# Attention in a two-layer kernel: key tiles 0 and 1 of a half are mixed at unit 5 of the half instead of unit 4

## The chip, the cores and the metric

The kernel runs on one core of a Trainium2 chip. The metric is the device time of one execution in microseconds (us), as the median of three runs. The engines are TensorE (PE in the profile, its weight loads PEld), VectorE (DVE), ScalarE (ACT), GpSimd (POOL) and the queue of SyncE (SP), which issues most of the transfers.

## The reference, cut to what matters

Two layers are computed on x of 4 batches, 1024 tokens and 512 channels: a retention layer, a gated FFN with fp8-rounded weights, an attention layer with LoRA weights, and a ternary FFN, each with a residual and a layer norm. The change is in the attention layer:

```python
q = _split(lora_linear(x, Wq, bq, Bq, Aq))      # 16 heads of 32
k = _split(lora_linear(x, Wk, bk, Bk, Ak))
v = _split(lora_linear(x, Wv, bv, Bv, Av))
scores = jnp.einsum('bhqd,bhkd->bhqk', q, k) * SCALE
attn = jax.nn.softmax(scores, axis=-1)
out = jnp.einsum('bhqk,bhkd->bhqd', attn, v)
return lora_linear(out, Wo, bo, Bo, Ao)
```

## The kernel before

`attention_phase` works in 16 steps. Step n is one batch b = n // 4 and one group g = n % 4 of four heads. Batch 0 is written out, batches 1 and 2 are one loop body, batch 3 is written out. A step has two halves of 512 queries and a half has 16 units, so a step has 32 units e. Every engine has its own instruction list, written unit by unit in the same order, and they meet only through semaphores.

In a unit TensorE makes two score tiles of 128 keys by 512 queries (`score`, L2107) and ScalarE takes their exponential (`exp`, L1846). The score bank of a head pair is used again in the next unit, so the next unit's first score waits for this unit's exponential. Two units complete one key tile kt of four heads. The rest of a unit is, in the order in which TensorE issues it:

- **maxima for the next step**: 32 tiles of two matmuls (`max_scores`, L2090) in a step, from unit 3, 4 or 5 to unit 27. Most even units have one, most odd units two. VectorE reduces each (`row_maximum`, L1944). There are two banks, so tile t waits for the reduction of tile t-2.
- **fills**: accumulations of 12 matmuls into one single bank, `fill_ps`. "q" is a tile of queries or keys for step n+2 (`project`, L2056, taken by ScalarE in `qk_scaled`, then `qk_high`, and GpSimd in `qk_low`, L1752, then stored and stacked by SP through DRAM). "v" is a tile of values for this or the next batch (`values`, L2066, taken by VectorE in `keep_v`, L1920). "o" is a tile of the output projection of the batch before (`output`, L2075, taken by VectorE in `add_skip`, L1928, with statistics behind it, L1931). A new fill waits in `wait_taken` until the one before has been taken out of the bank.
- **mixing**: `weigh` (L2120) multiplies one key tile's probabilities with v, into `mix_ps`. `MIX_UNITS` says at which unit of a half which key tiles are mixed. It comes last in its unit. Tile 7 is mixed in the first unit of the next half. Key tile 0 waits for `z_made`, that is for `make_z` (L1976) of the half before.

VectorE's order in a unit is: sums turned (unit 2, L1955), `invert` and `make_z` (unit 3 of a half), then the unit's maxima, then the copies of the fills that end in the unit. GpSimd adds up probabilities of key tiles 0 to 5 (L1742, L1746: ten instructions in a half) in units 2 to 11, with the `qk_low` of a fill that ended in unit e-1 behind the sum of unit e.

Which matmuls of which fill stand in which unit is found by `fill_plan` when the kernel is built. It gives each unit a load: 2 for its scores, 2 for a maximum, 4.4 for each key tile mixed there, and more in units 0, 1 and 15 of a half. It then looks for the lowest level at which all fills end in time, and pours the fills into what is left below that level:

```python
for e in range(UNITS):
    at = e % HALF_UNITS
    load[e] += 4.4 * len(MIX_UNITS.get(at, ())) + {0: 8.8, 1: 5.0, HALF_UNITS - 1: 5.0}.get(at, 0.0)
...
spare = min(spare, 3.0) + max(level - load[e], 0.0)
...
if e < first or (done == 0 and spare + to_come < 0.6 * rest):
    continue
now = rest if e == limit else min(rest, int(spare + 0.5))
```

In an even unit the unit's fills all stand ahead of the mixing in one slot; in an odd unit half of them stand in a first slot and half in a second, behind the second maximum. The plan depends on b and g, and all engines follow it.

Of the kernel before, what the change touches and what calls it, by code (L numbers as in the profile page):

```python
# [1398 lines left out]
def attention_phase(nc, x_in, x_out, ident, ones, w_hi, w_lo, bias_cols, biases, inverse, exp_scale, out_scale, x_tok, turned,  # L1399
# [30 lines left out]
    STORES = 3 * 16  # L1430
    M_FIRST, M_END = (3, 4, 5, 4), 28
    R_UNIT = 29
    MIX_UNITS = {4: (0, 1), 6: (2,), 8: (3,), 10: (4,), 12: (5,), 14: (6,)}
    TURN_UNITS = {1: (0, 1, 2, 3), 2: (4, 5), 3: (6, 7)}
    PRODUCTS = 3 * KT
    SQUARE = 32
# [7 lines left out]
    def max_tiles(g, e):  # L1444

        units = range(M_FIRST[g], M_END)
        odd = [u for u in units if u % 2]
        twice = MAXES - len(units)
        double = {odd[i * len(odd) // twice] for i in range(twice)}
        counts = [(u in units) + (u in double) for u in range(UNITS)]  # L1450
        return range(sum(counts[:e]), sum(counts[:e + 1]))
# [5 lines left out]
    def fill_plan(b, g):  # L1457
# [28 lines left out]
# [3 lines that stand above are left out]
            load[e] += 2.0 * len(max_tiles(g, e)) if steps_next else 0.0  # L1489
# [59 lines left out]
    with ExitStack() as stack:  # L1549
# [488 lines left out]
        def _(pe):  # L2038
# [72 lines left out]
            def weigh(b, n, g, half, kt):  # L2111

                pe.wait_ge(exp_made, n * SCORES + PAIR * (half * HALF_UNITS + 2 * (kt + 1)))
                if g == 0 and half == 0:
                    pe.wait_ge(v_made, b * TILES + kt + 1)
                if kt == 0:

                    need(pe, z_made, n * HALVES + half)
                for j in range(G_HEADS):
                    last = nc.tensor.matmul(mix_ps[j * HEAD:(j + 1) * HEAD, :],  # L2120
                                            v[:, kt, (G_HEADS * g + j) * HEAD:(G_HEADS * g + j + 1) * HEAD],
                                            probs[:, kt % RING, j], start=(kt == 0), stop=(kt == KEY_TILES - 1))
                last.then_inc(weighed, 1)
# [65 lines left out]
            def body(b):  # L2189

                taken = (b, 0, -1, "r", 0) if is_first(b) else (b, 0, b * GROUPS - 1, "v", 5)
                for g in range(GROUPS):
                    n = b * GROUPS + g
                    plan = fill_plan(b, g)
                    for e in range(UNITS):
# [18 lines left out]
                        half, at = e // HALF_UNITS, e % HALF_UNITS  # L2214
                        for kt in MIX_UNITS.get(at, ()):
                            weigh(b, n, g, half, kt)
# [130 lines left out]
```

## Time and profile before

| what | value |
|---|---|
| median of 3 runs | 2856.48 us (2853.91 to 2859.05) |
| the profiled execution's own time | 2856.47 us |
| its span in the trace | 2854.7 us |
| mean granted TensorE clock | 0.971 |
| attention's steps in the trace | 1075 to 2334 us |

The span is what the trace shows of the program; 1.8 us lie outside it. A step is 67 to 89 us long, a unit 1.2 to 5 us.

### The profile page before, as it was taken

The numbers are of one execution on the slowest core, as the hardware profiler recorded it, in microseconds if no ns is written. First come the engines' busy times: TensorE is split into PE (matmuls) and PEld (weight loads), VectorE is DVE, ScalarE is ACT, GpSimd is POOL, SyncE is SP. The second block draws the span as 40 slices with busy tenths as digits, with TensorE's granted clock in tenths as the row PEclk, the third lists the DMA queues.
The fourth block names the chain that finished last, engine by engine and source line by source line (L and its number), as shares of the span: only waits on it lengthen the run. The fifth ranks groups of instructions, "written<-read, shape, count | busy, mean of one in ns | idle before, by whom it ended". The sixth has DMA issues, their size and how long they took to land. (4 is left out here: it accounts for less than half of the span.)

```text
span 2854.7 us, 36493 instructions
## 1 busy us (share of the span) xinstructions
PE 2648.9 (93%) x13043; PEld 1254.1 (44%) x13043; DVE 1588.3 (56%) x2110; ACT 1129.5 (40%) x1838; POOL 959.3 (34%) x544
## 2 busy tenths in 40 slices
PE   7999979999999699999999999998998878999998
PEld 6888855555555422232333223232322224444443
DVE  4788855444467655665566556665555522444343
ACT  2323222222222215665546645566555632222221
POOL 0000000000000116777666767568766760000000
PEclk9999989999999879999999999999999998999999
DMA  5133352100013120212122210213111201001100
GB/s 159 59 137 107 121 195 100 33 30 30 29 60 123 67 89 12 74 46 85 31 67 75 75 46 23 82 45 97 23 60 56 109 1 45 30 30 44 44 30 30
DMA packets 102448, 185.56 MB, mean 65 GB/s; under 512 B 12688, under 2 KB 25104, under 8 KB 101520
## 3 DMA queue, kind: packets, MB, share of 16 engines
q1 hardware_dynamic: 98736, 178.69, 19.1%
q10 hardware_dynamic: 3552, 4.79, 0.5%
q8 instruction: 93, 1.52, 0.2%
q14 instruction: 67, 0.55, 0.1%
HBM read 113.86 MB, written 69.34 MB: 64 GB/s over the span
## 5 line engine op out<-in xcount | busy, mean ns | idle before, releaser
L1846 ACT ACTIVATE att_probs<-att_score_ps,att_exp_scale 128x512 f32<-128x512 f32 x1024 | 644.6, 684 | 478.8 <-PE att_score_ps L2107 466.1
L1944 DVE TENSOR_REDUCE att_row_max<-att_max_ps 128x1 f32<-128x1024 f32 x512 | 608.9, 1219 | 288.3 <-PE att_max_ps L2090 287.2
L1746 POOL TENSOR_TENSOR att_prob_sums<-att_prob_sums,att_probs 128x1024 f32<-128x1024 f32 x256 | 598.9, 2356 | 50.5 <-ACT att_probs L1846 49.0
L2107 PE MATMUL att_score_ps<-att_queries,att_keys 98*128 98x512 f16 x1024 | 328.1, 389 | 54.1 <-ACT att_probs L1846 41.0
L1146 POOL TENSOR_TENSOR ffn_var_eps<-ffn_moments,ffn_eps 128x4 f32<-128x4 f32 x16 | 5.2, 325 | 1015.4 <-DVE ffn_moments L1252 1015.4
L2090 PE MATMUL att_max_ps<-att_keys,att_queries 96*128 96x512 f16 x1024 | 313.0, 395 | 25.1 <-DVE att_row_max L1944 13.7
L2120 PE MATMUL att_mix_ps<-att_probs,att_v 128*32 128x512 f32 x2048 | 270.9, 613 | 2.1 <-DVE att_z L1976 2.0
L2107 PEld LDWEIGHTS att_score_ps<-att_queries,att_keys 98*128 98x128 f16 x1024 | 80.7, 98 | 382.7 <-ACT att_probs L1846 236.7
L1742 POOL TENSOR_TENSOR att_prob_sums<-att_probs 128x1024 f32<-128x1024 f32 x64 | 149.9, 2356 | 294.0 <-ACT att_probs L1846 294.0
L1179 ACT ACTIVATE small<-ffn_gate_ps,gate_scale 128x512 f32<-128x512 f32 x96 | 66.0, 688 | 397.9 <-PE ffn_up_ps L1353 394.9
L1286 DVE TENSOR_TENSOR ffn_products<-ffn_up_ps,ffn_products 128x512 f32<-128x512 f32 x88 | 60.7, 690 | 260.5 <-ACT ffn_products L1179 260.5
L1289 DVE SCALAR_TENSOR_TENSOR small<-ffn_up_ps,up_scale,small 128x512 f32<-128x512 f32 x96 | 71.9, 749 | 220.8 <-ACT small L1179 220.2
L1179 ACT ACTIVATE ffn_products<-ffn_gate_ps 128x512 f32<-128x512 f32 x88 | 52.5, 597 | 348.8 <-PE ffn_up_ps L1353 348.8
L2056 PE MATMUL att_fill_ps<-turned,kept 128*128 128x512 f16 x672 | 176.4, 379 | 10.3 <-DVE att_sums_turned L1955 10.3
L1353 PE MATMUL ffn_gate_ps<-turned,w_gate_up 128*128 128x512 f16 x768 | 182.2, 380 | 1.4 <-DVE turned L1206 1.4
L1353 PE MATMUL ffn_up_ps<-turned,w_gate_up 128*128 128x512 f16 x768 | 181.4, 379 | 0.0
L1353 PE MATMUL ffn_gate_ps<-ffn_splits,kept 128*128 128x512 f16 x704 | 168.0, 382 | 1.4 <-DVE ffn_splits L1206 1.4
L2090 PEld LDWEIGHTS att_max_ps<-att_keys,att_queries 96*128 96x128 f16 x1024 | 94.4, 99 | 170.2 <-DVE att_row_max L1944 58.3
L1353 PE MATMUL ffn_up_ps<-ffn_splits,kept 128*128 128x512 f16 x704 | 166.4, 379 | 0.0
L1365 PE MATMUL ffn_down_ps<-w_down,ffn_hid_hi 128*128 128x512 f32 x384 | 166.3, 433 | 0.0
L1365 PE MATMUL ffn_down_ps<-w_down,ffn_hid_lo 128*128 128x512 f32 x384 | 151.7, 395 | 0.0
L1365 PE MATMUL ffn_down_ps<-turned,ffn_hid_hi 128*128 128x512 f16 x352 | 133.4, 379 | 0.0
(218 smaller groups left out, 3817.5 us busy)
## 6 DMA issues: line engine op xcount, KB each, us to landing
rows<-after_stage SPq DMA_DIRECT2D x24, 1024.0 KB, 8.5
att_query_rows<-small SPq DMA_DIRECT2D x48, 256.0 KB
att_key_rows<-small SPq DMA_DIRECT2D x48, 256.0 KB
att_queries<-att_query_rows SPq DMA_DIRECT2D x32, 384.0 KB, 4.8
att_keys<-att_key_rows SPq DMA_DIRECT2D x32, 384.0 KB, 6.3
ret_x_tok<-in_L_attn_x SPq DMA_DIRECT2D x8, 1024.0 KB, 5.4
after_stage<-kept SPq DMA_DIRECT2D x8, 1024.0 KB, 4.4
after_stage<-ffn_total SPq DMA_DIRECT2D x8, 1024.0 KB, 5.2
```

Of the source, the lines that this page charges most:

```text
L1179: nc.scalar.activation(gated[:, (u * HT + j) % 2], gate_ps[:, tile_slot(last and u == 1, u, j)], gate_function, scale=scale).then_inc(gate ...
L1289: nc.vector.scalar_tensor_tensor(out=hidden[:, m], in0=up_ps[:, up_slot], scalar=up_scale[:, j:j + 1], in1=gated[:, m], op0=ALU.mult, op1= ...
L1353: last = nc.tensor.matmul(bank[:, tile_slot(final, u, j)], weight[:, k, j * P:(j + 1) * P], part[:, u, k], start=(k == 0 and part is x_hi) ...
L1365: last = nc.tensor.matmul(down_ps[:, t], part[:, j % RING, t * P:(t + 1) * P], w_down[:, j], start=(j == 0 and part is hid_hi), stop=(j == ...
L1742: nc.gpsimd.tensor_tensor(sums, probs[:, 0, heads], probs[:, 1, heads], ALU.add).then_inc(pooled, 1)
L1746: nc.gpsimd.tensor_tensor(sums, sums, probs[:, kt % RING, heads], ALU.add).then_inc(pooled, 1)
L1846: nc.scalar.activation(probs[:, kt % RING, PAIR * pair + i], score_ps[:, i], ACT.Exp, scale=exp_scale[:, 0:1]).then_inc(exp_made, 1)
L1944: nc.vector.tensor_reduce(row_max[:, t:t + 1], max_ps[:, t % 2], AX.XY, ALU.max, negate=True).then_inc(maxed, 1)
L2056: last = nc.tensor.matmul(bank, w_parts[a][:, which, k, group * P:(group + 1) * P], x_parts[c][:, k, half * CHUNK:(half + 1) * CHUNK], sta ...
L2090: last = nc.tensor.matmul(max_ps[:, t % 2, kh], queries[0:3 * HEAD, parity, j, qt * P:(qt + 1) * P], keys[0:3 * HEAD, parity, j, kh * CHUN ...
L2107: nc.tensor.matmul(score_ps[:, i], keys[:, g % 2, j, kt * P:(kt + 1) * P], queries[:, g % 2, j, half * CHUNK:(half + 1) * CHUNK], start=Tr ...
L2120: last = nc.tensor.matmul(mix_ps[j * HEAD:(j + 1) * HEAD, :], v[:, kt, (G_HEADS * g + j) * HEAD:(G_HEADS * g + j + 1) * HEAD], probs[:, kt ...
```

## The change

The key tiles 0 and 1 are mixed at unit 5 of a half instead of unit 4. The ring of four probability buffers is unchanged.

```diff
     M_FIRST, M_END = (3, 4, 5, 4), 28
     R_UNIT = 29
-    MIX_UNITS = {4: (0, 1), 6: (2,), 8: (3,), 10: (4,), 12: (5,), 14: (6,)}
+    MIX_UNITS = {5: (0, 1), 6: (2,), 8: (3,), 10: (4,), 12: (5,), 14: (6,)}
     TURN_UNITS = {1: (0, 1, 2, 3), 2: (4, 5), 3: (6, 7)}
```

`fill_plan` reads `MIX_UNITS` too. The load of units 4 and 20 falls by 8.8 and that of units 5 and 21 rises by 8.8, and the fills are placed anew. The lists below give the matmuls of each fill in each unit, worked out from the code above; "25:0+1" is nothing in the first slot of unit 25 and one matmul in the second.

```
batches 1 to 3, g = 0, before   v6 3:3+3 5:3+3; v7 6:4 7:4+4; q0 8:3 9:3+3 10:3; ... q3 18:6 19:3+3;
                                o0 20:2 21:3+3 22:4; o1 23:4+4 24:3 25:0+1; o2 26:7 27:2+3; o3 28:12
                       after    v6 3:3+3 4:6; v7 5:1+1 6:3 7:3+4; q0 8:4 9:3+3 10:2; ... q3 18:6 19:3+3;
                                o0 20:9 22:3; o1 23:4+4 24:4; o2 25:3+3 26:3 27:1+2; o3 28:12
batches 1 to 3, g = 1, before   o4 3:5+5 5:1+1; o5 6:7 7:2+3; o6 8:4 9:4+4; ... q1 18:6 19:3+3; q2 21:4+4 22:3 23:0+1
                       after    o4 3:5+5 4:2; o5 5:1+2 6:4 7:2+3; o6 8:4 9:4+4; ... q1 18:6 19:3+3; q2 20:8 22:3 23:0+1
batches 0 to 2, g = 2, before   q0 4:3 5:2+2 6:1 7:2+2; q1 8:1 9:2+2 10:2 11:2+3; q2 18:9 19:1+2; q3 20:3 21:1+2 22:2 23:2+2
                       after    q0 4:10 6:1 7:0+1; q1 8:4 9:1+2 10:1 11:2+2; q2 18:8 19:2+2; q3 20:7 22:1 23:2+2
batches 0 to 2, g = 3, before   q0 3:5+6 5:0+1; q1 6:7 7:2+3; q2 8:6 9:3+3; q3 10:6 11:3+3;
                                v0 21:6+6; v1 22:4 23:3+3 24:2; v2 25:4+5 26:3; v3 27:4+5 28:3; v4 29:6+6; v5 30:12
                       after    q0 3:6+6; q1 4:11 6:1; q2 7:6+6; q3 8:6 9:3+3;
                                v0 21:2+3 22:6 23:0+1; v1 24:9 25:1+2; v2 26:9 27:1+2; v3 28:12; v4 29:6+6; v5 30:12
batch 0, g = 1,        before   q0 3:3+4 5:2+2 6:1; q1 7:1+2 ... 11:1+1; q2 18:8 19:2+2; q3 21:2+3 22:1 23:1+2 24:1 25:1+1
                       after    q0 3:3+4 4:5; q1 5:0+1 ... 10:1; q2 11:1+2 12:1 13:1+2 14:5; q3 18:2 19:1+2 20:5 22:1 23:0+1
```

Batch 0, g = 0 is placed much as before, and step 14 (batch 3, g = 2) has no fills. In step 15 the fills start at unit 23 in both. The planner's level for g = 3 is 12.5 before and 14.5 after, for g = 0 in the middle batches 12.0 and 11.8, for g = 1 11.9 and 11.9, for g = 2 9.8 and 9.4.

## Rows read from the trace of the kernel before

**Rows 1.** The page, part 1: busy time and share of each engine.

```profile
PE 2648.9 (93%) x13043; PEld 1254.1 (44%) x13043; DVE 1588.3 (56%) x2110; ACT 1129.5 (40%) x1838; POOL 959.3 (34%) x544
```

**Rows 2.** Attention's stretch: length, busy PE, PEld, DVE, ACT, POOL, then PEclk.

```profile
1075.40:2334.40 1259.00, 1155.70 (x6215) 367.71 (x6219) 726.13 (x777) 735.42 (x1206) 889.28 (x451) 0.98 0.19 57
```

**Rows 3.** The waits of PE in attention: us in total, times, longest us.

```profile
PE att_score_ps L2107 <- ACT att_probs L1846: 41.0, 99, 1.5
PE att_fill_ps L2075 <- DVE rows L1928: 10.7, 12, 1.2
...
PE att_max_ps L2090 <- DVE att_row_max L1944: 9.8, 22, 1.9
PE att_max_ps L2090 <- DMA att_keys<-att_key_rows: 6.3, 4, 4.0
...
PE att_mix_ps L2120 <- DVE att_z L1976: 2.0, 4, 0.8
```

**Rows 4.** The timeline, step 7 (g = 3): units 20, 21 and the start of 22.

```profile
1663.65 0.60 PE L2107 MATMUL att_score_ps<-att_queries,att_keys 98*128 98x512 f16 x2
...
1664.86 3.48 DVE L1944 TENSOR_REDUCE att_row_max<-att_max_ps 128x1 f32<-128x1024 f32 x3
...
1666.13 0.61 PE L2090 MATMUL att_max_ps<-att_keys,att_queries 96*128 96x512 f16 x2 [1.88 <-DVE att_row_max L1944]
...
1666.67 1.92 PE L2120 MATMUL att_mix_ps<-att_probs,att_v 128*32 128x512 f32 x16
...
1669.40 2.75 PE L2066 MATMUL att_fill_ps<-kept,turned 128*128 128x512 f16 x12
...
1672.00 0.60 PE L2107 MATMUL att_score_ps<-att_queries,att_keys 98*128 98x512 f16 x2
1672.20 0.69 DVE L1920 SCALAR_TENSOR_TENSOR att_v<-att_fill_ps,att_bias_rows 128x512 f32<-128x512 f32 x1 [1.37 <-PE att_fill_ps L2066]
```

**Rows 5.** The timeline, step 4 (g = 0): unit 6, fill v7 behind v6.

```profile
1389.80 0.60 PE L2107 MATMUL att_score_ps<-att_queries,att_keys 98*128 98x512 f16 x2
...
1390.54 0.68 DVE L1920 SCALAR_TENSOR_TENSOR att_v<-att_fill_ps,att_bias_rows 128x512 f32<-128x512 f32 x1
...
1391.28 1.04 PE L2066 MATMUL att_fill_ps<-kept,turned 128*128 128x512 f16 x4 [0.45 <-DVE att_v L1920]
```

**Rows 6.** The timeline, step 4: units 25 and 26, fill o2 behind o1.

```profile
1441.56 0.61 PE L2107 MATMUL att_score_ps<-att_queries,att_keys 98*128 98x512 f16 x2
...
1442.63 2.36 DVE L1944 TENSOR_REDUCE att_row_max<-att_max_ps 128x1 f32<-128x1024 f32 x2 [1.39 <-PE att_max_ps L2090]
...
1443.09 0.69 PE L2107 MATMUL att_score_ps<-att_queries,att_keys 98*128 98x512 f16 x2
...
1444.91 0.74 DVE L1928 SCALAR_TENSOR_TENSOR rows<-att_fill_ps,att_out_scale,rows 128x512 f32<-128x512 f32 x1
...
1445.71 0.39 PE L2075 MATMUL att_fill_ps<-kept,att_z_hi 128*128 128x512 f16 x1 [1.18 <-DVE rows L1928]
```

**Rows 7.** The timeline, step 5 (g = 1): unit 6, fill o5 behind o4.

```profile
1473.62 0.60 PE L2107 MATMUL att_score_ps<-att_queries,att_keys 98*128 98x512 f16 x2
...
1476.02 0.39 PE L2075 MATMUL att_fill_ps<-kept,att_z_hi 128*128 128x512 f16 x1 [1.18 <-DVE rows L1928]
```

**Rows 8.** The timeline, step 6 (g = 2): unit 5's first maximum.

```profile
1556.93 0.60 PE L2090 MATMUL att_max_ps<-att_keys,att_queries 96*128 96x512 f16 x2 [0.90 <-DMA att_keys<-att_key_rows]
```

**Rows 9.** The timeline, step 14 (g = 2): unit 5.

```profile
2206.66 0.60 PE L2107 MATMUL att_score_ps<-att_queries,att_keys 98*128 98x512 f16 x2
...
2211.30 1.89 PE L2090 MATMUL att_max_ps<-att_keys,att_queries 96*128 96x512 f16 x4 [4.04 <-DMA att_keys<-att_key_rows]
```

**Rows 10.** The timeline, step 1 (GpSimd's sums) and step 2 (unit 5's first maximum).

```profile
1202.43 11.60 POOL L1746 TENSOR_TENSOR att_prob_sums<-att_prob_sums,att_probs 128x1024 f32<-128x1024 f32 x5
...
1231.63 0.59 PE L2090 MATMUL att_max_ps<-att_keys,att_queries 96*128 96x512 f16 x2 [1.31 <-issue]
```

**Rows 11.** Busy time by stretch behind the wait of step 14; PEclk is the granted clock.

```profile
2211.00:2217.00 6.00, 5.70 (x17) 1.32 (x18) 3.58 (x3) 1.26 (x2) 4.71 (x3) 0.50 1.04 334
```

## The prediction

> **What bounds the kernel now.** I read the page first [rows 1]. TensorE is busy 93% of the span, and no other engine passes 56%. The change touches attention alone, so the next view is the busy time of its stretch [rows 2]: 1155.70 of 1259.00 us on TensorE, so 103 us of idle at most are there to be won or added to. GpSimd comes next with 889 us, which matters below. Then the waits of PE in that stretch [rows 3]: the reader is to see that they have several owners, ScalarE's exponentials (41.0 us), VectorE's copies out of the fill bank (10.7 us for "o" alone), its reductions (9.8 us), and the stacked keys (6.3 us). The wait for z, from which the mixing at unit 4 could be thought to suffer, is 2.0 us in all. So the move of the mixing itself has almost nothing to win. What it does is to shift fills, and the question is which of them now have to be handed over in a bad place. For that I went through the timeline unit by unit.
>
> **The prices, from rows.** Twelve fill matmuls take from 1669.40 to 1672.00, 0.217 us each [rows 4]; two scores and one maximum at the head of a unit are four such matmuls, 0.87. Mixing two key tiles is 1.92 [rows 4], one tile I take as half with its start, 1.07. In an odd unit with two maxima, which starts at u, VectorE begins the first reduction at u+1.07 and has done both at u+3.43 (1441.56, then 1442.63 and 2.36) [rows 6]. A copy of "v" is 0.69 [rows 4] and TensorE goes on 0.06 behind it (1390.54 + 0.68 to 1391.28) [rows 5]; the copy of "o" is 0.74 [rows 6]. The copy stands behind the unit's reductions in VectorE's order. So a fill that ends in a short odd unit with two maxima frees the bank only at u+4.18, and if the next fill stands in the following even unit, TensorE waits. One that ends in an even unit has a mixing behind it as cover; at units 4 and 20 that cover is now gone, and at 5 and 21 it is there instead.
>
> **g = 3, second half (steps 3, 7, 11).** Before, v0 to v3 end at units 21, 24, 26, 28, three of them under a mixing; only 21 to 22 waits, less than 0.1. Before, the wait of 1.88 for a reduction at unit 20 [rows 4] stands ahead of the mixing; after, it stays, since the maximum comes ahead of it in the same unit, and the next maximum waits about 0.25 more, as VectorE still has three reductions to the end at 1668.34. After, v0, v1 and v2 end in the odd units 23, 25, 27. Unit 23 has 7 matmuls, 1.52 us, and v1 is wanted at 1.52 + 0.87 = 2.39: wait 4.18 - 2.39 = 1.8. Unit 25 has 9, 1.95 us: 4.18 - 2.82 = 1.4. Unit 27 has one maximum, so its copy ends at about u+3.0; with 7 matmuls and only two scores ahead the fill is wanted at 1.95: wait 1.05. Together 0.25 + 1.8 + 1.4 + 1.05 - 0.1 = 4.4. First half: q3 ends at unit 9 instead of 11, one more pair of light units where VectorE's reductions set the pace (0.6), one wait at 5 to 6 less (0.4): 0.2 added. Per step 4.6, less what the slack of the copies takes: I take 4.4, three steps, **13.2 us added**.
>
> **g = 0 (steps 4, 8, 12).** Before, v7 at unit 6 is wanted at 1389.80 + 0.87 = 1390.67 and starts at 1391.28 [rows 5]: 0.6 goes away, 0.1 comes back at unit 5. Before, o2 at unit 26 is wanted at 1443.96 and starts at 1445.71 [rows 6]: 1.75 goes, because o1 now ends at 24 under a mixing; unit 27 is shorter by two matmuls and its handover to o3 waits about 0.3 more. Per step 2.0 less, **6.0 us less** in all.
>
> **g = 1 (steps 5, 9, 13).** o5 at unit 6 is wanted at 1474.49 and starts at 1476.02 [rows 7]: 1.5 goes. o4 now ends at 4, a short unit (6 matmuls) whose cover has left: its reduction ends at u+2.3, the copy at u+3.05, o5 is wanted at u+2.17, so 0.9 comes. **1.8 us less.**
>
> **g = 2.** In steps 6 and 10 unit 5 waits for the stacked keys until a moment that the transfer sets (1556.93) [rows 8]. What TensorE does before that moment is free: before, three fill matmuls and the mixing, 2.6; after, ten fill matmuls, 2.17. So 0.4 comes, and 0.25 where q0 ends in a short unit 7: 0.7 per step, **1.4 us added**. In step 14 there are no fills, and the 1.92 of mixing that stood ahead of the wait of 4.04 [rows 9] is now behind it, in a stretch at half clock [rows 11]. VectorE's reductions are behind it as well and take some of it back; I take 1.8 for the first half, 0.7 for the second, **2.5 us added**. Bounds: nothing, if the reductions set the pace all through, and 3.8, the mixing at half clock.
>
> **Batch 0, steps 0 to 2.** In step 1 q3 starts earlier and makes units 18 and 19 short, while VectorE is at z: unit 20's maximum waits as in [rows 4], about 1.2; light units at the end 0.8 more, and light units 12 to 14 are filled, 0.7 less: 1.4 added. But q3 ends at 23 instead of 25, so its `qk_low` stands two sums of 2.32 us earlier in GpSimd's list [rows 10], 4.6 us, and so do its stores and the stacking, and the wait of 1.31 at step 2's unit 5 [rows 10] goes with what hangs on it: 1.5 less. Step 0: 0.1 less. **0.2 us less.** Step 15 gives nothing: its first "o" waits for GpSimd's z_lo, and that engine's sums have the same start.
>
> **What lies beside other work.** The same matmuls are issued, so none is added. The mixing one unit later frees the ring of four buffers one unit later; ScalarE wants the buffer of key tile 0 at unit 8, three units on, so that costs nothing, and if units 6 and 7 were gone it would cost up to one unit's 1.92. z_high on ScalarE at unit 4 does not move. The GpSimd sums do not move.
>
> **Sum.** 13.2 - 6.0 - 1.8 + 1.4 + 2.5 - 0.2 = 9.1 us. The profiled execution took 2856.47, its span 2854.7 with 1.8 around it, and the median is 2856.48, so the same sum holds against both: 2865.6.
>
> **The clock.** In step 14, behind an idle stretch of 4.04 us, the granted clock is 0.50 for 6 us, the level of 1.2 GHz [rows 9, 11]. The Trainium skill, page "TensorE: Matmul & The Clock Gate", Part 1, says that throttled is the default and activity releases it. By that rule longer waits call for more such stretches. I price a stretch at 1.6 us, as an estimate: the mixing of two tiles in it takes twice its 1.92 [rows 4], less 0.3 for what the reductions hide. That is a rival below, not a term.
>
> **The rivals.**
>
> (a) The forecast: the handovers of "v" in g = 3 outweigh those saved in g = 0 and 1. 2865.6, own range 2862.5 to 2869. Chance 0.58.
>
> (b) The losses and gains nearly cancel: VectorE gets ahead during each wait, so the later ones in g = 3 shrink to a third (units 25 and 27), 1.6 less in each of three steps, and step 14 costs nothing: 9.1 - 4.8 - 2.5 = 1.8, 2858.3. For it: reductions do set the pace there. Against it: each copy waits for reductions of its own unit. Chance 0.22.
>
> (c) Faster: the lower level of the planner in g = 0 and g = 2 and the mixing behind two maxima, which feeds VectorE before TensorE's longest piece. If a copy got ahead of the second reduction in g = 3, its handovers would cost what [rows 5] show at most, 0.6 or less; from under 0.3 us each the sign turns. Then g = 3 adds 1, and the sum is 1 - 6.0 - 1.8 + 1.4 - 0.2 = -5.6, 2850.9; in a few cases a little more. Against it is the order of VectorE's list. Chance 0.07.
>
> (d) The clock: two to four more stretches at half clock on top of (a): 9.1 + 3.2 to 6.4, 2869 to 2872. For it the waits of 1.4 to 1.9 in a row in g = 3, and step 14's idle stretch growing from 4 to 6 us [rows 9]; against it that such short waits in [rows 6, 7] lie at a mean clock of 0.98 [rows 2]. Chance 0.13.
>
> **How the numbers follow.** A difference under 0.2%, 5.7 us, is about what a measurement of this kernel can't tell from none. Slower by more: most of (a), all of (d), 0.71. Within: (b), the low end of (a), part of (c), 0.24. Faster: 0.05. The range leaves out (c) and the high end of (d): 2855.5 to 2870.5.
>
> **What would show it.** In g = 3 steps, units 24, 26 and 28 with PE waiting 1 to 2 us for L1920, and steps 3, 7, 11 longer by 4 us or so. In g = 0 steps the waits at units 6 and 26 gone and the steps 2 us shorter; g = 1 0.6 shorter. In step 14 the wait at unit 5 longer than 4.04 by about 2. The sum is wrong if VectorE's copies in g = 3 start as soon as the fill ends.

## The result, and the profile after

The changed kernel takes 2873.03 us (2869.03 to 2876.17, six runs) beside 2855.88 for the kernel before: ratio 1.0058, 95% interval 1.0048 to 1.0068, slower by 14 to 19 us. Timed a second time, beside other kernels, it came to 2867.31 against 2856.45, ratio 1.0048 (1.0034 to 1.0063). Forecast was 2865.6 with a range to 2870.5. The direction was right and the size too small: the first measurement lies outside the range, the second inside it. The profiled execution after took 2869.03, its span 2867.2, so 12.5 us more than the span of before. It is the shortest of the six, 4.0 under their median, so no trace shows that part of the 17 us.

Part 1 of the page after, which answers to [rows 1]:

```profile
PE 2660.1 (93%) x13043; PEld 1254.1 (44%) x13043; DVE 1589.1 (55%) x2110; ACT 1128.7 (39%) x1838; POOL 959.3 (33%) x544
```

The same 13043 matmuls are busy 11.2 us longer. Waits alone would not make busy time. The busy time by stretch says where to look: first attention, beside [rows 2], then 3.2 us of unit 21 of step 7 (length, busy PE, PEld, DVE, ACT, POOL, then PEclk).

```profile
1074.60:2345.00 1270.40, 1166.61 (x6203) 368.17 (x6207) 726.49 (x773) 733.69 (x1205) 889.25 (x451) 0.97 0.18 57
1667.40:1670.60 3.20, 3.20 (x8) 1.13 (x9) 2.72 (x3) 1.26 (x2) 3.20 (x3) 0.50 0.00 0
```

Attention is 11.4 us longer and TensorE's mean granted clock in it has gone from 0.98 to 0.97. The second row is a stretch at 0.50, the 1.2 GHz level, where this step had none before. The waits of PE in attention, beside [rows 3] (us in total, times, longest):

```profile
PE att_score_ps L2107 <- ACT att_probs L1846: 40.9, 103, 1.5
PE att_max_ps L2090 <- DVE att_row_max L1944: 13.0, 30, 1.9
...
PE att_fill_ps L2066 <- DVE att_v L1920: 10.2, 12, 1.1
PE att_max_ps L2090 <- DMA att_keys<-att_key_rows: 7.0, 3, 5.4
...
PE att_fill_ps L2075 <- DVE rows L1928: 5.9, 9, 0.9
```

The same view of before has for the "v" handovers:

```profile
PE att_fill_ps L2066 <- DVE att_v L1920: 2.4, 6, 0.5
```

The "o" handovers have fallen from 10.7 to 5.9 and the "v" handovers have risen from 2.4 to 10.2. That is the trade that was forecast. Its places in step 7, in the timeline (unit 20 starts at 1664.87, unit 21 at 1668.17, 24 at 1678.12, 26 at 1685.69, 28 at 1692.39):

```profile
1664.87 0.60 PE L2107 MATMUL att_score_ps<-att_queries,att_keys 98*128 98x512 f16 x2
...
1667.35 1.03 PE L2090 MATMUL att_max_ps<-att_keys,att_queries 96*128 96x512 f16 x2 [1.89 <-DVE att_row_max L1944]
1668.17 1.06 PE L2107 MATMUL att_score_ps<-att_queries,att_keys 98*128 98x512 f16 x2
...
1671.48 1.92 PE L2120 MATMUL att_mix_ps<-att_probs,att_v 128*32 128x512 f32 x16
...
1678.12 0.61 PE L2107 MATMUL att_score_ps<-att_queries,att_keys 98*128 98x512 f16 x2
...
1680.68 0.61 PE L2066 MATMUL att_fill_ps<-kept,turned 128*128 128x512 f16 x2 [1.12 <-DVE att_v L1920]
...
1685.69 0.59 PE L2107 MATMUL att_score_ps<-att_queries,att_keys 98*128 98x512 f16 x2
...
1687.82 2.12 PE L2066 MATMUL att_fill_ps<-kept,turned 128*128 128x512 f16 x9 [1.09 <-DVE att_v L1920]
...
1692.39 0.61 PE L2107 MATMUL att_score_ps<-att_queries,att_keys 98*128 98x512 f16 x2
...
1693.82 2.55 PE L2066 MATMUL att_fill_ps<-kept,turned 128*128 128x512 f16 x11 [0.82 <-DVE att_v L1920]
```

A fill wanted 0.87 (in unit 28: 0.43) behind the start of its unit comes 2.56, 2.13 and 1.43 behind it: waits of 1.69, 1.26 and 1.00, forecast as 1.8, 1.4 and 1.05. What was not forecast stands at the top. Ahead of unit 21, pairs of matmuls show 1.03 and 1.06 where they show 0.60 elsewhere: that is the half clock of the row at 1667.40.

Step 14, beside [rows 9]:

```profile
2217.63 1.89 PE L2090 MATMUL att_max_ps<-att_keys,att_queries 96*128 96x512 f16 x4 [5.35 <-DMA att_keys<-att_key_rows]
```

and the stretch around it, beside [rows 11]:

```profile
2213.40:2223.70 10.30, 6.07 (x22) 1.31 (x23) 2.36 (x2) 0.14 (x2) 6.51 (x4) 0.50 1.01 311
```

The wait has grown from 4.04 to 5.35, and the stretch at half clock around it from 6.8 us to 10.2.

The table has the lengths of some steps from one step's first exponential to the next's, worked out from the traces, and the time at half clock between the first and the last exponential. The stretch that is under way at the first exponential, which every trace has, is left out of it. "All 16" is from the first exponential to the last.

| us | step 1 | 2 | 3 | 7 | 11 | 12 | 13 | 10 | 14 | all 16 | at half clock |
|---|---|---|---|---|---|---|---|---|---|---|---|
| before | 66.9 | 73.5 | 86.0 | 86.5 | 83.7 | 84.2 | 81.9 | 74.2 | 68.9 | 1257.1 | 34.1 |
| after | 68.3 | 72.0 | 89.5 | 92.2 | 90.8 | 82.3 | 81.3 | 73.4 | 74.6 | 1270.1 | 61.4 |

Of the 27.3 us more at half clock, 10.2 lie at units 20 and 21 of steps 3, 7 and 11, another 10.3 in step 14 and 6.8 in step 15. The stretches at the ends of the other steps add up to the same before and after.

### The profile page after: what moved, and what is told of

Read it like the earlier page. It is cut to its first block and busy times, and to the rows that moved or that the text cites. A ratio compares the mean times of both kernels' runs of the same rounds, so it can differ in the third digit from the quotient of the medians.

```text
span 2867.2 us, 36493 instructions
## 1 busy us (share of the span) xinstructions
PE 2660.1 (93%) x13043; PEld 1254.1 (44%) x13043; DVE 1589.1 (55%) x2110; ACT 1128.7 (39%) x1838; POOL 959.3 (33%) x544
## 5 line engine op out<-in xcount | busy, mean ns | idle before, releaser
L1944 DVE TENSOR_REDUCE att_row_max<-att_max_ps 128x1 f32<-128x1024 f32 x512 | 609.8, 1220 | 300.2 <-PE att_max_ps L2090 299.1
L2107 PE MATMUL att_score_ps<-att_queries,att_keys 98*128 98x512 f16 x1024 | 330.8, 391 | 53.6 <-ACT att_probs L1846 40.9
L2090 PE MATMUL att_max_ps<-att_keys,att_queries 96*128 96x512 f16 x1024 | 312.0, 397 | 27.3 <-DVE att_row_max L1944 16.8
L2120 PE MATMUL att_mix_ps<-att_probs,att_v 128*32 128x512 f32 x2048 | 274.9, 621 | 0.1
L2107 PEld LDWEIGHTS att_score_ps<-att_queries,att_keys 98*128 98x128 f16 x1024 | 80.6, 98 | 387.8 <-ACT att_probs L1846 244.0
L2056 PE MATMUL att_fill_ps<-turned,kept 128*128 128x512 f16 x672 | 172.3, 379 | 10.3 <-DVE att_sums_turned L1955 10.3
L2090 PEld LDWEIGHTS att_max_ps<-att_keys,att_queries 96*128 96x128 f16 x1024 | 94.3, 99 | 170.9 <-DVE att_row_max L1944 63.0
```

The costliest lines, as they stand in the source:

```text
L1944: nc.vector.tensor_reduce(row_max[:, t:t + 1], max_ps[:, t % 2], AX.XY, ALU.max, negate=True).then_inc(maxed, 1)
L2056: last = nc.tensor.matmul(bank, w_parts[a][:, which, k, group * P:(group + 1) * P], x_parts[c][:, k, half * CHUNK:(half + 1) * CHUNK], sta ...
L2090: last = nc.tensor.matmul(max_ps[:, t % 2, kh], queries[0:3 * HEAD, parity, j, qt * P:(qt + 1) * P], keys[0:3 * HEAD, parity, j, kh * CHUN ...
L2107: nc.tensor.matmul(score_ps[:, i], keys[:, g % 2, j, kt * P:(kt + 1) * P], queries[:, g % 2, j, half * CHUNK:(half + 1) * CHUNK], start=Tr ...
```

## The experiments

Theory A was that about 9 us are handovers, as summed in the prediction, and the rest is more time at half clock. Theory B was that handovers cost twice what I had priced. Theory C was that the place of the mixing alone costs it. The kernels below have some lines more than the two above: L1944 is L1952 there and L2066 is L2074, L2075 is L2083, L2090 is L2098, and where scores are repeated L2107 is L2116 and L2120 is L2136. The cuts of code leave out what is the same. The runs come from three sessions on three chips, e2 to e4, e5 to e8 and e9 to e12. The kernel before was timed in each, at 2856.34, 2855.65 and 2856.45. A difference between kernels of two sessions is less sure than one within a session.

**The mixing at unit 5 with the plan of before** would have been the plainest cut. It has no measured time: with that plan v0 of the next batch is done at unit 21 of g = 3, and VectorE would overwrite value tile 0 while the mixing of key tile 0, now in the same unit behind it, still reads it. So the plan has to move with the mixing in that group.

**The plan alone.** The mixing stays at 4 and the planner is told 5: `weigh` goes by `mix_units`, `fill_plan` by `plan_units`.

```diff
+    MIX_REST = {6: (2,), 8: (3,), 10: (4,), 12: (5,), 14: (6,)}
...
+    def mix_units(b, g):
...
+        return {(4): (0, 1), **MIX_REST}
...
+    def plan_units(b, g):
...
+        return {(5): (0, 1), **MIX_REST}
```

> The mixing stays at unit 4, but the fills are placed by the new plan. Theory A: the waits of g = 3 at units 24, 26, 28 are there in full (1.7, 1.3, 1.1 us), those of g = 0 and g = 1 are gone, the clock is as before: 2 to 6 us slower. Theory B: 12 us slower or more. Theory C: no slower than before.

Measured: 2866.32 beside 2856.34, ratio 1.0047 (1.0034 to 1.0060), 10 us by the medians. The waits of its PE:

```profile
PE att_max_ps L2098 <- DVE att_row_max L1952: 14.9, 44, 1.9
...
PE att_fill_ps L2074 <- DVE att_v L1928: 10.2, 12, 1.1
...
PE att_fill_ps L2083 <- DVE rows L1936: 4.8, 6, 0.9
```

The v waits are those of the changed kernel to the tenth, with the mixing not moved at all. Theory C falls: the new plan is enough for 10 us. But 10 us is above the 2 to 6 of theory A, and the interval reaches the 12 of theory B. Its half clock is 30.7 us, no more than before, so the clock is not the reason here. Steps 3, 7, 11 grow by 3.7, 4.5 and 4.7. What I had left out is probably that with mixing and plan apart the fills double up with the mixing in unit 4 and leave unit 5 short: steps 0 and 1 are 1.2 and 3.1 longer in this kernel, and its waits for reductions are 14.9 us in 44 places instead of 9.8 in 22. So in batch 0 the plan alone is worse than the plan with its mixing (+3.9 us against -0.4), and this run as a whole doesn't size the handovers of the change.

**Group 3 left out, and group 3 alone.** `mix_units(b, g)` and `plan_units(b, g)` give 5 or 4 by group. The cut is of the run without group 3; the other has `5 if g == 3 else 4`.

```diff
+    def mix_units(b, g):
...
+        return {(4 if g == 3 else 5): (0, 1), **MIX_REST}
```

> The changed kernel with group 3's steps left as before (mixing and plan). Theory A: the terms of g = 0, 1, 2, batch 0 and step 14 of the sum are left, -4 us, plus up to 3 of clock in step 14: between 4 faster and 1 faster. Theory B: the same signs at double size, 8 faster, as g = 3 then carries 25. Theory C: 12 slower.

> Before, with group 3's steps alone changed (mixing at unit 5 and the new plan). Theory A: 13.2 us of handovers plus 3 to 6 of half clock at unit 21: 15 to 19 slower, and e3 and e4 add up to the change. Theory B: 25 slower. Theory C: 4 slower.

Measured: without group 3 2854.59, ratio 1.0000 (0.9991 to 1.0009); group 3 alone 2870.24, ratio 1.0051 (1.0038 to 1.0064). Group 3 carries the change. Its v waits are 11.5 us in 15 places:

```profile
PE att_fill_ps L2074 <- DVE att_v L1928: 11.5, 15, 1.1
```

The rest gives 2 us by the medians, within theory A's 1 to 4, though its ratio can't tell it from nothing. 14 us for group 3 alone lies just under the 15 to 19 expected. Theory B wanted 8 faster and 25 slower: it falls. The two runs were to add up to the change. They add up to 12 us, and the change was 17 in its first session and is 11 in a later one (e9 below).

**Keeping TensorE busy in its own waits.** To try the clock by itself, the second score matmul of a unit is issued again a few times into its own bank before it is signalled, in places where TensorE waits anyway. It writes the same scores again, so the results stay the same. The cut is of `repeats(b, g, e)`, which says how often `score(n, g, e, 1)` is issued again.

```diff
+                if g == 3 and not is_last(b):
+                    return {18: 2, 19: 2, 20: 8}.get(e, 0)
```

> The changed kernel, and in the steps of g = 3 of batches 0 to 2 the second score matmul of units 18, 19 and 20 is issued 2, 2 and 8 times more (same operands, same bank, before it is signalled), in time in which TensorE waits for VectorE anyway. Theory A (about 9 of the 17 us are handovers, the rest half clock, much of it at the mixing of unit 21): unit 21 of steps 3, 7, 11 runs at full clock, 4.1 to 4.2 us instead of 5.2 to 6.6, and the kernel is 3 to 7 us faster than the changed one, +10 to +14 to before. Rival (what slows unit 21 is something else, such as the reductions): 12 matmuls more in each step and no gain, +17 to +20.

> The kernel before with the same repeated matmuls. Theory A: half-clock stretches at unit 20 of g = 3 are rarer before, one in three steps, so 0 to 2 us faster than before. Rival: 12 matmuls of 0.217 in three steps are paid in part, up to 3 us slower.

Measured: the changed kernel with it 2861.21, ratio 1.0017 (1.0007 to 1.0026); the kernel before with it 2853.24, ratio 0.9994 (0.9985 to 1.0003). 36 matmuls are added and the changed kernel is 6 to 12 us faster for it (2867.31 and 2873.03 without, both of other sessions; the ratios' intervals do not overlap). Expected were 3 to 7 faster and 10 to 14 above the kernel before; it is 5.6 above it. The kernel before is 2.4 faster with them by the medians, where 0 to 2 were expected. Step 7 of the changed kernel with the repeats, in the timeline:

```profile
1662.75 2.32 PE L2116 MATMUL att_score_ps<-att_queries,att_keys 98*128 98x512 f16 x10
1665.06 0.60 PE L2098 MATMUL att_max_ps<-att_keys,att_queries 96*128 96x512 f16 x2
1665.51 0.74 PE L2116 MATMUL att_score_ps<-att_queries,att_keys 98*128 98x512 f16 x2
1666.20 0.60 PE L2098 MATMUL att_max_ps<-att_keys,att_queries 96*128 96x512 f16 x2
1666.64 1.25 PE L2074 MATMUL att_fill_ps<-kept,turned 128*128 128x512 f16 x5
1667.81 1.93 PE L2136 MATMUL att_mix_ps<-att_probs,att_v 128*32 128x512 f32 x16
```

and the busy time of that stretch:

```profile
1662.70:1669.60 6.90, 6.90 (x38) 2.20 (x36) 5.50 (x6) 3.12 (x6) 6.90 (x4) 1.00 0.01 2
```

The ten matmuls fill the hole in which TensorE waited 1.89 for the reduction, the maximum no longer waits, and the stretch runs at 1.00. Units 20 and 21 together take 6.8 us in all three steps, against 8.6, 8.3 and 9.8 in the changed kernel. With the same repeats on both sides, steps 3, 7 and 11 are 88.0, 90.5, 88.0 after and 84.3, 86.1, 83.8 before: 3.7, 4.4 and 4.2 of pure plan, where the prediction had 4.4. None of these six steps has any half clock. Both runs are of one session, and by their medians the change costs 8.0 us when both kernels have the repeats.

> The changed kernel with repeated score matmuls in step 14 alone: 16 more at unit 5, where TensorE waits 6 us for the stacked keys, and 2, 2, 4 at units 18, 19, 20. Theory A: the half-clock stretch behind the wait goes, the mixing of unit 5 takes 1.9 instead of 3.5 us, and step 14 is 2 to 4 us shorter, the kernel +13 to +15. Rival (step 14 is paced by the reductions and by the transfer): step 14 within 0.5 us, the kernel +17.

This kernel had, beside those of step 14, the repeats of g = 3 as well, contrary to what its expectation says; e10 below has step 14 alone. Measured: 2856.75, ratio 1.0009 (1.0000 to 1.0018). With both sets of repeats the changed kernel is 1.1 us above the kernel before, 4.5 under e5 and 3.5 above e6, which has the repeats of g = 3 alone. Step 14, unit 5:

```profile
2209.20 5.53 PE L2116 MATMUL att_score_ps<-att_queries,att_keys 98*128 98x512 f16 x17 [0.19 <-ACT att_probs L1854]
2216.01 1.04 PE L2098 MATMUL att_max_ps<-att_keys,att_queries 96*128 96x512 f16 x4 [1.28 <-DMA att_keys<-att_key_rows]
2216.97 1.92 PE L2136 MATMUL att_mix_ps<-att_probs,att_v 128*32 128x512 f32 x16
```

The keys come when they come, but behind them four matmuls of maxima take 1.04 instead of 1.89 and the mixing 1.92. Step 14 is 69.7 us long instead of 72.8 in e5 and 74.6 in the changed kernel.

**The savings of g = 0 and g = 1 alone.**

> Mixing at unit 5 and the new plan in the steps of g = 0 and g = 1 of batches 1 to 3 alone, everything else as before. The sum on record gives 6.0 + 1.8 = 7.8 us faster than before; with a clock that is no worse, 5 to 9 faster. If the savings are lost to half clock as the costs grew by it, within 3 us of before.

Measured: 2853.61, ratio 0.9991 (0.9982 to 1.0000), 2 us faster where 5 to 9 were expected. Its steps of g = 0 and 1 are short as forecast, 82.4 and 80.5 for steps 12 and 13, but units 20 of steps 3, 7 and 11 took 6.35, 6.38 and 6.29, of which two took 4.75 in the trace before, and unit 5 of step 14 8.1 instead of 6.6: about 4.7 us given back at half clock in steps that this kernel doesn't touch. That fits the second case of the expectation. The trace is of an execution 2.8 under the median, so part of the missing gain is in no trace. It shows too that a step of g = 3 with the mixing at 4 is open to half clock at unit 20.

**The change once more, step 14 alone, and a shift.** The shift is 8 repeated scores in step 0.

> The changed kernel once more, unchanged, beside the next three on one chip. Theory A (handovers plus half clock, both properties of the program): +15 to +19 again, with some 55 to 65 us of granted half clock between the first and the last score. If the share of the clock was an accident of the first session, +9 to +12.

> The changed kernel with the repeated score matmuls in step 14 alone (16 at unit 5; 2, 2, 4 at units 18 to 20). The kernel of e7 had in fact those of g = 3 as well. Theory A: what e7 gained over e5, 4 us, is step 14's: 4 less than e9, +11 to +15. If the gain of e7 came from g = 3 alone: the same as e9.

> The kernel before with 8 score matmuls more at unit 2 of step 0, which moves all that follows by up to 1.7 us against the clock's own rhythm. Theory A: 0 to 3 us slower. If the kernel before only had luck in where half-clock stretches fell, a shift costs it 5 us or more.

Measured: the change again 2867.31, 1.0048 (1.0034 to 1.0063), with 51.2 us at half clock. That is 10.9 us, under the 15 to 19 of theory A and in the 9 to 12 that were to mean that part of the clock's share was an accident of the first session; the half clock is under the 55 to 65 expected as well. With step 14 kept busy it is 2863.35, 1.0026 (1.0014 to 1.0037): 4.0 less than e9, as expected, but 6.9 above before, where 11 to 15 were expected. The shifted kernel before took 2859.13, 1.0011 (1.0002 to 1.0020), 2.7 more, inside the 0 to 3. So by this one shift the kernel before was not just lucky in its phase. The cost of the changed kernel is there in both sessions, but its size moved by 6 us.

Step 11 of e9 happens to have no half clock. Its units 20 and 21, and below them the same units of the changed kernel's first trace:

```profile
2000.96:2008.05 7.09, 5.12 (x31) 1.44 (x29) 5.62 (x6) 3.04 (x5) 7.09 (x4) 1.00 0.00 0
1996.40:2006.28 9.88, 8.00 (x31) 2.11 (x29) 5.80 (x6) 3.04 (x5) 9.10 (x5) 0.65 0.00 0
```

The two units, with the same 31 matmuls and no repeats, are 7.09 us long at 1.00 and 9.88 at a mean of 0.65. The whole step is 88.1 us long, 4.4 more than step 11 of before, which has no half clock either.

**The version that the runs point to.**

> The version the runs point to: mixing at unit 5 and the new plan for g = 0 and g = 1 of batches 1 to 3 only (as e8), and the repeated score matmuls of e5 in g = 3, 10 at unit 5 and 2, 2 at units 18, 19 of step 14. Theory A: handovers -7.8 and -2 of clock: 2845 to 2850. If savings are taken back by the clock as in e8: 2851 to 2855.

Measured: 2846.84 beside 2856.45, ratio 0.9956 (0.9942 to 0.9970), inside the 2845 to 2850 of theory A and faster than both kernels. e8, the same without repeats, took 2853.61 in another session. The waits of e12:

```profile
PE att_fill_ps L2083 <- DVE rows L1936: 5.9, 9, 0.9
...
PE att_max_ps L2098 <- DVE att_row_max L1952: 3.7, 17, 0.4
PE att_max_ps L2098 <- DMA att_keys<-att_key_rows: 3.5, 4, 2.2
```

It has 30.7 us at half clock, none of it at units 18 to 28 of steps 3, 7 and 11, and the saved "o" handovers of the new plan without its "v" handovers.

## Why the prediction was right or wrong

In the terms of the sum, with the steps of the first trace after less those of before:

| term | forecast, us | traces, us |
|---|---|---|
| g = 3, steps 3, 7, 11 | +13.2 | +16.4 |
| g = 0, steps 4, 8, 12 | -6.0 | -6.8 |
| g = 1, steps 5, 9, 13 | -1.8 | -0.4 |
| g = 2, steps 6 and 10 | +1.4 | -1.7 |
| step 14 | +2.5 | +5.6 |
| batch 0, steps 0 to 2 | -0.2 | -0.4 |
| step 15 | 0 | +0.4 |

**Handovers in g = 3: right.** Waits of 1.69, 1.26, 1.00 at units 24, 26 and 28, forecast 1.8, 1.4, 1.05; 3.7 to 4.4 a step with the clock set aside (e5 against e6, and step 11 of e9), forecast 4.4.

**g = 0 and g = 1: right where the clock is the same.** 84.2 to 82.3 in step 12 (forecast -2.0), 81.9 to 81.3 in step 13 (forecast -0.6). Steps 4 and 5 have a stretch at half clock after and none before, and are 0.4 shorter and no shorter at all. Step 9 has one too and is 0.2 longer. Step 8 has less of it than before and is 4.4 shorter, so that the sum for g = 0 comes out near its forecast in part by luck.

**Steps 0 to 2: right.** +1.4 and -1.5 in steps 1 and 2 as forecast; the wait of 1.31 at step 2's unit 5 is gone, so the earlier place in GpSimd's order does move the stacking.

**g = 2: wrong sign, small.** Forecast +0.7 a step, measured -1.0 in step 6 and -0.7 in step 10, and -0.8 to +0.5 in the other traces with the mixing at 5 in all groups. Of the -1.0 a part is clock, as step 6 had a stretch at half clock before and none after. The moment at which the keys land was taken as fixed from the step's start, but in step 6 it came 4.4 us behind unit 4's start instead of 5.4.

**Step 14: mis-sized.** Forecast +2.5, measured +5.6 in the first trace, +2.7 in e9, and +3.9 in e3 and +3.8 in e5, which leave step 14 as in the changed kernel. The wait took the mixing behind it as said, and the half clock lasted longer.

**The clock: the step that failed.** The prediction put more half clock as "a rival below, not a term", with 0.13, and argued against it that such short waits lie at a mean clock of 0.98. Both traces of the change show it: 61.4 and 51.2 us at half clock against 34.1 (and 30.7 and 37.5 in e6 and e11, which have the mixing and the plan of before). It is not the new v waits that do it, for no trace has a stretch at half clock that begins at units 22 to 28 of steps 3, 7 and 11. Two places do.

One is units 20 and 21 of steps 3, 7 and 11. TensorE waits 1.9 us there in both kernels, but before the 1.92 of mixing stood right behind the wait in unit 20, and after it stands a unit later. Where g = 3 is mixed at 5 and has no repeats (after, e4, e9, e10), 11 of 12 such steps have half clock at these units. Where g = 3 is as before (before, e3, e8, e11) it is 6 of 12, with the new plan and the mixing still at 4 (e2) 1 of 3, and with the repeats (e5, e6, e7, e12) none of 12. So the hole is older than the change, and the change makes half clock in it more frequent, by few traces. The other place is step 14, where the wait for the keys grew. The five traces with the mixing at 5 in all groups are 1270.1, 1267.2, 1263.3, 1263.9 and 1260.0 us long at 61.4, 51.2, 44.4, 41.0 and 34.1 us of half clock, roughly 0.37 us of time for each, as an estimate, since three of them have repeats as well. The total is no price by itself, since part of it lies in waits: without group 3 there are 47.8 us of it at the time of the kernel before. The Trainium skill, page "TensorE: Matmul & The Clock Gate", Part 1, has it that activity releases the throttle. By that rule the repeats of e5 should free the stretch, and they do.

The account of the 17 (or 11) us, as far as it can be drawn: e5 less e6, the change with the holes of g = 3 filled on both sides, is 8.0 us, beside the 9.1 of the sum. So the sum was about right for all but the clock of g = 3, at which it put nothing; in it g = 2 and step 14 were off in opposite directions. The second measurement leaves 3 us for that clock. The first leaves 9, of which its trace shows 4 (16.4 in g = 3, where e5 less e6 has 12.2). The repeats say much the same: those in g = 3 save about 6 in the changed kernel (2867.31 to 2861.21) and 2.4 in the kernel before. Those in step 14 save about 4 (2867.31 to 2863.35, and 4.5 from e5 to e7). They were not tried in the kernel before. In e12, where step 14 is mixed at 4 and has 14 repeats, it is 69.1 us long, beside 68.9 before, so they seem to have little to save there. That the second measurement lies inside the range owes nothing to the clock, which the sum left out: it was smaller that time.

The 6 us between the two sessions stay open. Their runs overlap (2869.0 to 2876.2 and 2865.9 to 2875.1), and the two traces, of the shortest execution of each, are 2.9 us apart, most of it in steps 11 and 14, which have less half clock in e9. What sets that was not found.

Rival (b), that VectorE would get ahead, is excluded by the waits at units 26 and 28. Rival (c) needed waits under 0.3. Rival (d), more half clock on top of the handovers, is the one whose mechanism the runs bear out. It gave 2869 to 2872, and the two measurements are 2867 and 2873, one on either side. Its count of two to four more stretches was low: the first trace has six more, e9 five.

## What to carry to other kernels

When a constant feeds a planner, the moved instruction is the smaller part of the change: work out the new plan and look at each handover of a single buffer, above all one that ends in a short stage whose taker has other work queued ahead of the copy. Work taken out of a stage that already waits cost twice here, once as cover and once as the clock that fell there more often. Such a hole can be tried out cheaply, by issuing again a matmul that is harmless there.

## What the runs showed of the hardware

Added matmuls made a kernel faster: 36 repeated scores in waits of TensorE, ten matmuls in 2.32 us, saved 6 us or more (2867.31 or 2873.03 to 2861.21), and 24 in step 14 saved 4 (2867.31 to 2863.35). In steps 3, 7 and 11 half clock came behind stretches in which TensorE was partly busy, with waits of no more than 1.9 us, and was not bound to long idle times: the start of unit 21 of step 7 ran at 0.50 behind a wait of 1.89. Two units with the same 31 matmuls and waits between them were 7.09 us long at full clock and 9.88 with the clock at a mean of 0.65.
